# Attention's value product in three reduced products, and token places by a scan

## The chip, the cores and the metric

The kernel runs on one core of one Trainium2 chip. The metric is the device time of one execution in microseconds, the median of several runs. The engines named below are PE (TensorE, matrix products; PEld is its weight load), ACT (ScalarE), DVE (VectorE), POOL (GpSimd, here it issues the indirect DMAs) and SP (it issues the direct DMAs). Each engine takes its instructions in the order in which the program lists them, and waits at an instruction until the semaphores it names have their counts.

## The reference

```python
x = x + 0.5 * ffn(layernorm(x))      # x: 8 batches x 1024 tokens x 128
x = x + attn(layernorm(x))
x = x + 0.5 * ffn(layernorm(x))

# attn: hidden 256, one head
hid = silu(xn @ W_hidden + b_hidden); v, gate = hid[..., :256], hid[..., 256:]
qk = silu(xn @ W_qk + b_qk); q, k = scaled and shifted copies of qk
attn = square(relu(q @ k.T / 1024))
out = ((attn @ v) * gate) @ W_out + b_out

# ffn: 8 experts, the best 2 of them for each token, and a shared expert
scores = softmax(x @ gate_w.T); idx = top_k(scores + gate_b, 2)
y = sum over the two of scores * expert(x);  z = shared_expert(x)
```

## The kernel before

All of x lies in SBUF, 128 tokens x 1024 values for each of the 8 batches. The program is one list of slots, made by `schedule()`, and each engine walks the same list, doing its own part of every stage that stands in a slot. Stages are `prep` (for one batch before a feed-forward part: norm, logits of the router, shared expert, rank, and the place to which each token is scattered), `table`, `exp` (one tile of 256 gathered tokens through one expert), `comb` (gather the two results of each token and add them), `att` (the parts of attention of one batch but the two large products), `score` and `value`. In time: about 170 us of `prep` for the first feed-forward part, its expert tiles until about 410 us, then attention with the `prep` of the second feed-forward part woven in until about 890 us, then its expert tiles and the last `comb`.

In attention each batch has 16 slots. `ATT` gives the slot of each small stage relative to the batch's base. `score(b, m)` for m = 0 to 7 stands in slot 2m - 2, `value(b, m, s)` in slots 2m and 2m + 1 (s = 0, 1). So while batch b is in its slots 12 to 15, the stages of batch b + 1 with offsets from -4 to -1 stand there too (`make_q0` and `v0` in 12, `make_k0` in 13, `score` 0 in 14, `v1` and `make_k1` in 15). The `prep` of batch b of the second part starts in slot 5 of batch b + 1 and lasts 21 slots.

Score: PE multiplies one half of the queries with two blocks of 128 keys, by `product()` (lines 446 to 449): both operands are kept as a high and a low part of the type fp32r, and three products high-high, low-high, high-low are added. It fills a PSUM tile of 128 x 1024. ACT then does Relu into `ua` (L803) and Square of `ua` in place (L805), and counts `a_done`. Value: PE multiplies `vf` (v, plain 32-bit) with `ua` (plain 32-bit) in L607, two matmuls for each s, summed over m in the two halves of the bank `accs`.

The PSUM tile `rp[1]` is shared by everything else in attention that is 1024 wide, in this order over one period: `v1`, `third_a`, `first_a`, `gate0`, `gate1`, `rest`, `down`, `qk`, `v0`. Each takes it when the stage that reads the one before has freed it: `times_a` (DVE, L1016) for `first_a`, ACT's `silu_g0` and `silu_g1` (L791) for the gates, `times_b` (DVE, L1020) for `rest`. In the same way `logits` needs both halves of `xt_l` (DVE, L929), `score` 0 needs `make_k0` (DVE, L1175 to L1179), `down` needs `act_b` (ACT, L717) which needs `times_b`, and `value` of m = 0 and m = 4 needs `accs` freed by `times_g1` and `times_g0` (DVE, L1186).

The order within a slot is by stage for PE, with `score` last for ACT, and by `vector_order` for DVE, where a smaller key goes first: `exp` 0; `times_g0`, `times_g1`, the residuals, `times_a`, `shift`, `place` 1; other `att` and `prep` 2; `times_b` and the `prep` splits 3; `comb` 4. DVE has no `score` stage.

Places of the tokens: `prefix` (L507 to L515) counts for each token how many came before it at its expert. The order is by tile of tokens, then partition. One matmul with a triangle counts in the tile, one with ones adds the carry of earlier batches, and seven with ones (56, 48, ... 8 columns) add the earlier tiles. DVE writes `sel` (L975) and sums it over the tiles into `red` (L977).

Of the kernel before, what the change touches and what calls it, by code (L numbers as in the profile page):

```python
# [16 lines left out]
P = 128  # L17
# [24 lines left out]
K_ID, K_MARGIN, K_TRI, K_ONES, K_E, K_J = 0, P, P + E * E, 2 * P + E * E, 3 * P + E * E, 3 * P + E * E + E  # L42
NCONST = K_J + NTMAX

# [15 lines left out]
def make_groups():  # L60
    out, k = [], 0
    for f in range(2):
        tile = 0
        for batches in GROUPS[f]:
# [24 lines left out]
ATT = dict(stats=-21, rstd=-18, norm0=-13, norm1=-12, turn0=-11, scale0=-10, split0=-9, turn1=-9, scale1=-8, split1=-7,  # L89
           qk=-6, silu_qk=-5, make_q0=-4, v0=-4, make_k0=-3, silu_v0=-3, make_k1=-1, v1=-1, silu_v1=0, make_q1=1,  # L90
           gate0=3, silu_g0=4, gate1=4, silu_g1=5, times_g0=8, add_bias=-6, project0=9, residual0=10,
# [12 lines left out]
def schedule():  # L104
# [33 lines left out]
    for n, b in enumerate(first.batches):  # L138
        comb(EXP_START + first.n_tiles + EXP_LAG + 1 + 9 * n, b)
    base = EXP_START + len(TILES[0]) + 8  # L140
    for b in range(B):
# [49 lines left out]
def vector_order(stage):  # L191
    if stage[0] == "exp":
        return 0
    name = stage[2] if stage[0] in ("att", "prep") else ""
    if name in EARLY:
        return 1
    return 3 if name in LATE or stage[0] == "prep" and name in ("split0", "split1") else 4 if stage[0] == "comb" else 2

# [39 lines left out]
def build(nc, x, cols, consts, raw_a, last_a, raw_e, last_e, raw2, wsmall, bv_in, out):  # L238
    with ExitStack() as ctx:
# [56 lines left out]
        sel = sb("sel", [P, KT * E], F32R)  # L296
        red, carry = sb("red", [P, E]), sb("carry", [P, E], F32R)
        w12 = [sb(f"w12_{i}", [P, 2 * KT]) for i in range(2 * B)]
# [28 lines left out]
        top[0] = here  # L327
        ua = [sb(f"ua{k}", [P, N]) for k in range(2)]
        assert top[0] >= after

# [3 lines left out]
        def split(name, n):  # L334
# [8 lines left out]
        (axf, ax_l), (kf, k_l), (qf, q_l) = (split(k, N) for k in ("ax_l", "k_l", "q_l"))  # L343
        vf = sb("vf", [P, KT * HID])
        gate = [sb(f"gate{k}", [P, N]) for k in range(2)]
# [22 lines left out]
        norm, route, xsum, tabs = Tick(sem("norm")), Tick(sem("route")), Tick(sem("xsum")), Tick(sem("tabs"))  # L368
        xn_done, xna_done, xh_done, lg_done, sl_done = (sem(k) for k in ("xn_done", "xna_done", "xh_done", "lg_done", "sl_done"))
        sel_done, carry_done, idx_done, tab_done, row_done = (  # L370
            sem(k) for k in ("sel_done", "carry_done", "idx_done", "tab_done", "row_done"))
# [5 lines left out]
            sem(k) for k in ("axh_done", "axl_done", "kqf_done", "kqh_done", "kql_done"))  # L377
        a_done, av_done = sem("a_done"), sem("av_done")

# [31 lines left out]
        def x_batch(t, b):  # L411
            return t[b].rearrange("(p t) d -> p (t d)", p=P)

        def xn_no(i):
# [9 lines left out]
        def _(pe):  # L424
# [35 lines left out]
            def prep(i, name):  # L460
# [32 lines left out]
                elif name == "down":  # L493
                    pe.wait_ge(sa_done, i + 1)
                    pe.wait_ge(sb_done, i + 1)
                    if i == 0:
                        pe.wait_ge(w_hi, 3)
                    u = use["down", i] = take_rp(big)
                    for t in range(KT):
                        mm(tile(u.t, t), tile(sa, t), tile(sd, 0), start=True, stop=False)  # L500
                        last = mm(tile(u.t, t), tile(sbf, t), tile(sd, 1), start=False, stop=True)  # L501
                    last.then_inc(u.full, 1)
                elif name == "prefix":
                    first = b == group_of(i).batches[0]
# [151 lines left out]
        def _(act):  # L656
# [137 lines left out]
            def score(b, m):  # L794
# [15 lines left out]
        def _(dve):  # L810
# [93 lines left out]
            def prep(i, name):  # L904
# [65 lines left out]
                elif name == "select":  # L970
                    dve.wait_ge(route.sem, route.n)
                    if i:
                        before = use["prefix", i - 1]
                        dve.wait_ge(before.full, before.filled)
                    v.tensor_scalar(te(sel[:]), rk, 2.0, None, ALU.is_lt).then_inc(sel_done, 1)  # L975
                    dve.wait_ge(sel_done, i + 1)
                    v.tensor_reduce(red[:], sel[:].bitcast(F32).rearrange("p (t e) -> p e t", e=E), AX.X, ALU.add)\  # L977
                        .then_inc(*route.up())
                elif name == "place":
                    u = use["prefix", i]  # L980
                    dve.wait_ge(route.sem, route.n)
                    dve.wait_ge(u.full, u.filled)
                    v.scalar_tensor_tensor(posf[:], erow.unsqueeze(1).to_broadcast([P, KT, E]), float(g.stride),
                                           te(u.t[:, 0:KT * E]), ALU.mult, ALU.add).then_inc(u.free, 1)
                    if b == g.batches[0]:
                        if g.k:
                            before = use["count", g.k - 1]
                            dve.wait_ge(before.full, before.filled)
                        v.tensor_copy(carry[:], red[:]).then_inc(carry_done, 1)
                    else:  # L990
                        dve.wait_ge(carry_done, i)
                        v.tensor_tensor(carry[:], carry[:].bitcast(F32), red[:], ALU.add).then_inc(carry_done, 1)
                    dve.wait_ge(u.free, u.freed)
# [143 lines left out]
            def att(b, name):  # L1137
# [16 lines left out]
                elif name in ("split0", "split1"):  # L1154
# [44 lines left out]

            run(weights, prep, table, exp, comb, att, order=vector_order)  # L1200

# [189 lines left out]
```

## Time and profile before

| | us |
|---|---|
| runs | 1230.71, 1233.58, 1236.65; median 1233.58 |
| profiled execution | 1232.34 |
| its span, first to last instruction | 1230.3 |
| PE busy | 1040.1 (85%) |
| DVE busy | 742.5 (60%) |
| ACT busy | 550.2 (45%) |
| POOL busy | 501.3 (41%) |
| mean granted TensorE clock | 0.929 |

The span is what the profile lists; 2.0 us of the execution lie around it. Busy shares are averages over stages with different limits, so they don't say which engine a stage waits for. A matmul's record is longer than the time by which it holds up the next one, since matmuls are pipelined; the distance from one start to the next is the cost.

### The profile page before, as it was taken

The page shows a single profiled execution, that of the slowest core. Times are in us where ns is not written, and L with a number is a line of the kernel's source. Part 1 is how long each engine was busy: PE and PEld are TensorE (multiplying, and loading weights), DVE is VectorE, ACT ScalarE, POOL GpSimd, SP SyncE. Part 2 cuts the span into 40 slices and gives each one's busy share as a digit, 9 for nine tenths or more (in the row PEclk, how much of TensorE's full clock was granted, in tenths as well). Part 3 has the DMA queues.
Part 4 walks back from the last instruction along what each step waited for, and adds up shares of the span by engine and source line. Part 5 has one row for each costly group of instructions (what it writes and reads, how often), then busy time and mean ns, then how long its engine had stood idle before and what let it go on. Part 6 is the DMA issues. An engine that isn't in the chain of part 4 may idle for free.

```text
span 1230.3 us, 20503 instructions
## 1 busy us (share of the span) xinstructions
PE 1040.1 (85%) x6064; PEld 857.0 (70%) x6064; DVE 742.5 (60%) x2321; ACT 550.2 (45%) x948; POOL 501.3 (41%) x524
## 2 busy tenths in 40 slices
PE   2677599989998899999999999999979889999100
PEld 2566589989998666667676767666669789999000
DVE  5787777655676655867565748564465564576322
ACT  2221245556665454453545454444345555666000
POOL 1276544440675365504040404050413130576576
PEclk9787799999999999999999999999989999999555
DMA  9211223343553111100000101110113233565222
GB/s 368 78 48 46 95 74 101 100 145 104 147 157 102 48 43 39 35 5 31 3 33 1 35 1 39 48 35 1 34 50 98 80 110 112 149 179 155 81 85 73
DMA packets 74282, 97.41 MB, mean 79 GB/s; under 512 B 14273, under 2 KB 62402, under 8 KB 73794
## 3 DMA queue, kind: packets, MB, share of 16 engines
q1 hardware_dynamic: 57794, 62.53, 15.6%
q0 software_dynamic: 16384, 33.59, 9.6%
q8 instruction: 54, 0.88, 0.3%
q14 instruction: 50, 0.41, 0.1%
HBM read 46.77 MB, written 49.28 MB: 78 GB/s over the span
## 4 chain that ended last, share of the span: by engine, by line
PE 75%; DVE 9%; issue 6%; POOL 5%; DMA 2%; ACT 2%; SPq 1%; POOLq 0%; DVEq 0%; ACTq 0%
PE accs L607 18%; PE rp L447 6%; PE rp L449 5%; PE rp L448 5%; POOL yg L1247 5%; PE rp L557 4%; PE rp L558 4%; PE rp L559 4%; PE m L453 3%; PE accs L574 3%; PE rp L500 3%; PE accs L575 3%; PE rp L501 3%; PE accs L453 3%; PE rp L547 3%
## 5 line engine op out<-in xcount | busy, mean ns | idle before, releaser
L1223 POOL DMA_INDIRECT xs<-xn,idx x256 | 253.7, 991 | 481.3 <-DVE idx L1001 407.6
L1247 POOL DMA_INDIRECT yg<-ys,row x256 | 244.0, 953 | 241.9 <-DMA ys<-yo 137.8
L607 PE MATMUL accs<-ua,vf 128*128 128x512 f32 x512 | 236.3, 593 | 0.0
L607 PEld LDWEIGHTS accs<-ua,vf 128*128 128x128 f32 x512 | 95.6, 190 | 82.3 <-issue 75.7
L1100 DVE TENSOR_TENSOR es_l<-rp,es_h 128x256 fp32r<-128x256 f32 x156 | 65.9, 422 | 128.1 <-ACT u L740 120.0
L803 ACT ACTIVATE ua<-rp 128x1024 f32<-128x1024 f32 x64 | 65.5, 1023 | 142.9 <-PE rp L449 134.5
L557 PE MATMUL rp<-wb,es_h 128*128 x312 | 116.7, 374 | 6.1 <-issue 5.4
L1129 DVE SCALAR_TENSOR_TENSOR X<-yg,w,X 128x128 f32<-128x128 f32 x256 | 78.5, 348 | 68.1 <-DMA yg<-ys,row 65.9
L733 ACT ACTIVATE es_h<-rp 128x256 fp32r<-128x256 f32 x156 | 59.7, 383 | 98.3 <-PE rp L559 91.8
L558 PE MATMUL rp<-wb,es_l 128*128 x312 | 102.4, 328 | 0.0
L559 PE MATMUL rp<-wb,es_h 128*128 x312 | 102.2, 328 | 0.0
L1111 DVE TENSOR_TENSOR u<-rp,u 128x352 f32<-128x352 f32 x156 | 81.9, 525 | 21.1 <-ACT u L740 4.5
L500 PE MATMUL rp<-sd,sa 128*128 128x128 f32 x256 | 55.8, 303 | 28.9 <-ACT sbf L717 17.7
L748 ACT ACTIVATE ht<-accs 128x512 f32<-128x512 f32 x91 | 54.4, 598 | 53.4 <-PE m L575 33.3
L758 ACT ACTIVATE hs<-u 128x352 f32<-128x352 f32 x156 | 76.4, 490 | 1.3 <-DVE u L1111 1.3
L547 PE MATMUL rp<-const,xld 128*128 128x128 f32 x312 | 61.9, 281 | 15.8 <-DVE sbf L1020 5.4
L574 PE MATMUL accs<-wd,ht 128*128 x364 | 72.5, 282 | 1.0 <-ACT ht L748 1.0
L575 PE MATMUL accs<-wd,ht 128*128 x364 | 72.2, 281 | 0.0
L740 ACT ACTIVATE u<-rp 128x352 f32<-128x352 f32 x156 | 71.5, 458 | 0.8 <-PE rp L559 0.8
L805 ACT ACTIVATE ua<-ua 128x1024 f32<-128x1024 f32 x64 | 67.8, 1059 | 2.0
L557 PEld LDWEIGHTS rp<-wb,es_h 128*128 128x128 f32 x312 | 60.2, 193 | 11.4 <-issue 11.4
L500 PEld LDWEIGHTS rp<-sd,sa 128*128 128x128 f32 x256 | 44.9, 217 | 31.9 <-issue 31.4
(189 smaller groups left out, 2419.1 us busy)
## 6 DMA issues: line engine op xcount, KB each, us to landing
xld<-xs SPq DMA_DIRECT2D x156, 128.0 KB
ys<-yo SPq DMA_DIRECT2D x156, 128.0 KB
X<-x SPq DMA_DIRECT2D x8, 512.0 KB, 16.2
xs<-xn,idx POOLq DMA_INDIRECT x256
xs<-zero SPq DMA_DIRECT2D x32, 128.0 KB
yg<-ys,row POOLq DMA_INDIRECT x256
out<-X SPq DMA_DIRECT2D x16, 256.0 KB
xs<-zero SPq DMA_DIRECT2D x4, 896.0 KB, 14.8
```

The source lines that it names most:

```text
L500: mm(tile(u.t, t), tile(sa, t), tile(sd, 0), start=True, stop=False)
L547: last = nc.tensor.transpose(u.t[:, at:at + P], tile(xld[n % 4], k), ident)
L557: mm(o, xh, wb[:, bass.ds(w, UP)], start=True, stop=False)
L558: mm(o, xl, wb[:, bass.ds(w, UP)], start=False, stop=False)
L559: last = mm(o, xh, wb[:, bass.ds(w + W_UL, UP)], start=False, stop=True)
L574: mm(tile(u.t, k), tile(ht[n % 2], 2 * k), wd[:, bass.ds(w + W_A, D)], start=True, stop=False)
L575: last = mm(tile(u.t, k), tile(ht[n % 2], 2 * k + 1), wd[:, bass.ds(w + W_B, D)], start=False, stop=True)
L607: last = mm(acc[k].t, vf[:, cut], half(ua[m % 2], s), start=(j == 0), stop=(j == KT - 1))
L1111: v.tensor_tensor(u3[n % 3][:], pair(u.t, 0, H), u3[n % 3][:], ALU.mult).then_inc(u.free, 1)
L1129: last = v.scalar_tensor_tensor(xtile(b, t), yg[:, at % 4, q, j, :], w12[i][:, j * KT + t:j * KT + t + 1], xtile(b, t), ALU.mult, ALU.add)
L1223: gp.indirect_dma_start(out=xs[g.k], out_offset=at, in_=tile(xn[xn_no(i)], t), in_offset=None)\
L1247: gp.indirect_dma_start(out=yg[:, at % 4, q, j, :], out_offset=None, in_=ys[g.k], in_offset=place)\
```

## The change

Three things. The value product is made like the score: `vf` gets a high and a low part (`split_v0`, `split_v1` on DVE: a copy to fp32r, then a subtraction in place), and so does the squared score (a second Square on ACT writes the high part `a_h`; a new DVE stage `score` subtracts it from `ua` in place, giving `a_l`, and counts `al_done`, for which `value` now waits). Each 32-bit matmul of L607 becomes a `product()` of three. The places: `sel` is laid out by expert and tile, DVE scans it along the tiles (the scan starts anew at each expert), and one matmul with ones takes the place of seven; `red` is gone, its sum is the last column of the scan. In the slots: attention starts 3 slots later after the experts' tiles, `make_q1` goes from offset 1 to 2, and DVE's `score` has key 2.5 in `vector_order`, so that it stands behind the `att` and `prep` stages with keys 1 and 2 and ahead of `times_b`, the `prep` splits and `comb`.

```diff
-           qk=-6, silu_qk=-5, make_q0=-4, v0=-4, make_k0=-3, silu_v0=-3, make_k1=-1, v1=-1, silu_v1=0, make_q1=1,
+           qk=-6, silu_qk=-5, make_q0=-4, v0=-4, make_k0=-3, silu_v0=-3, split_v0=-2, make_k1=-1, v1=-1, silu_v1=0, split_v1=1, make_q1=2,
...
-    base = EXP_START + len(TILES[0]) + 8
+    base = EXP_START + len(TILES[0]) + 11
...
+    if stage[0] == "score":
+        return 2.5
...
-                    mm(u.t[:, 0:KT * E], tri[:], sel[:], start=True, stop=False)
+                    mm(u.t[:, 0:KT * E], tri[:], by_tile(sel), start=True, stop=False)
...
-                    for t in range(KT - 1):
-                        last = mm(u.t[:, (t + 1) * E:KT * E], ones[:],
-                                  sel[:, t * E:(t + 1) * E].unsqueeze(1).to_broadcast([P, KT - 1 - t, E]),
-                                  start=False, stop=(t == KT - 2))
+                    pe.wait_ge(upto_done, i + 1)
+                    last = mm(u.t[:, 0:KT * E], ones[:], by_tile(upto), start=False, stop=True)
...
-                    pe.wait_ge(a_done, 8 * b + m + 1)
+                    pe.wait_ge(al_done, 8 * b + m + 1)
                     if h == 0 and jj % 2 == 0:
-                        u = use["v", b, jj // 2]
-                        pe.wait_ge(u.free, u.freed)
+                        pe.wait_ge(vl_done, 2 * b + jj // 2 + 1)
...
-                    last = mm(acc[k].t, vf[:, cut], half(ua[m % 2], s), start=(j == 0), stop=(j == KT - 1))
+                    last = product(acc[k].t, v_h[:, cut], v_l[:, cut], half(a_h[m % 2], s), half(a_l[m % 2], s),
+                                   start=(j == 0), stop=(j == KT - 1))
...
+                act_fn(a_h[m % 2][:], ua[m % 2][:], ACT.Square)
                 act_fn(ua[m % 2][:], ua[m % 2][:], ACT.Square).then_inc(a_done, 1)
...
-                    v.tensor_reduce(red[:], sel[:].bitcast(F32).rearrange("p (t e) -> p e t", e=E), AX.X, ALU.add)\
-                        .then_inc(*route.up())
+                    v.tensor_tensor_scan(upto[:], const[:, K_STEP:K_STEP + KT * E], sel[:].bitcast(F32), 0.0,
+                                         ALU.mult, ALU.add).then_inc(upto_done, 1)
...
+                elif name in ("split_v0", "split_v1"):
+                    q = int(name[-1])
+                    cut = slice(q * N, (q + 1) * N)
+                    u = use["v", b, q]
+                    dve.wait_ge(u.free, u.freed)
+                    v.tensor_copy(v_h[:, cut], vf[:, cut]).then_inc(vh_done, 1)
+                    dve.wait_ge(vh_done, 2 * b + q + 1)
+                    low(v_l[:, cut], vf[:, cut], v_h[:, cut]).then_inc(vl_done, 1)
...
-            run(weights, prep, table, exp, comb, att, order=vector_order)
+            def score(b, m):
+                dve.wait_ge(a_done, 8 * b + m + 1)
+                low(a_l[m % 2][:], ua[m % 2][:], a_h[m % 2][:]).then_inc(al_done, 1)
+
+            run(weights, prep, table, exp, comb, att, score, order=vector_order)
```

## Rows read from the trace of the kernel before

**Rows 1.** Windows: width, busy PE, PEld, DVE, ACT, POOL, granted clock, DMA, GB/s
```profile
624.00:687.00 63.00, 63.00 (x289) 43.72 (x288) 38.08 (x125) 28.96 (x32) 16.57 (x17) 1.00 0.06 18
...
772.00:775.00 3.00, 3.00 (x8) 2.34 (x7) 2.32 (x7) 1.42 (x2) 0.00 (x0) 0.50 0.39 131
...
900.00:912.00 12.00, 8.13 (x42) 5.99 (x41) 9.18 (x23) 5.82 (x12) 0.00 (x0) 0.99 0.12 34
```

**Rows 2.** The page's chain that ended last, by line
```profile
PE accs L607 18%; PE rp L447 6%; PE rp L449 5%; PE rp L448 5%; POOL yg L1247 5%; PE rp L557 4%; PE rp L558 4%; PE rp L559 4%; PE m L453 3%; PE accs L574 3%; PE rp L500 3%; PE accs L575 3%; PE rp L501 3%; PE accs L453 3%; PE rp L547 3%
```

**Rows 3.** Timeline of PE, slots 12 and 13: start us, us, instruction
```profile
692.64 0.47 PE L447 MATMUL rp<-q_h,k_h 128*128 128x512 f32 x1
...
694.10 1.88 PE L607 MATMUL accs<-ua,vf 128*128 128x512 f32 x4
...
697.70 1.88 PE L607 MATMUL accs<-ua,vf 128*128 128x512 f32 x4
699.42 0.60 PE L453 MATMUL m<-const,xn 128*128 128x128 f32 x4
```

**Rows 4.** Timeline of PE, slots 6 to 8 of the same period
```profile
672.89 0.92 PE L513 MATMUL m<-sel,ones 128*128 128x56 f32 x7
673.67 1.96 PE L607 MATMUL accs<-ua,vf 128*128 128x512 f32 x4
...
677.29 0.39 PE L500 MATMUL rp<-sd,sa 128*128 128x128 f32 x2
...
680.86 3.60 PE L607 MATMUL accs<-ua,vf 128*128 128x512 f32 x8
```

**Rows 5.** The instructions of one line (L977): durations ns min, median, max, starts
```profile
L977 DVE TENSOR_REDUCE red<-sel x16: 268/273/293, 47.7 to 966.1; 128x8 f32<-128x64 f32 x16
```

**Rows 6.** Timeline of DVE; brackets: idle before, and what ended it
```profile
638.35 0.69 DVE L929 TENSOR_TENSOR xt_l<-m,xt_h 128x512 fp32r<-128x512 f32 x1 [1.71 <-ACT xt_h L690]
638.96 0.54 DVE L1175 TENSOR_SCALAR k_lf<-xn,col 128x512 f32<-128x512 f32 x1
...
658.76 1.22 DVE L1016 TENSOR_TENSOR sa<-rp,sa 128x1024 f32<-128x1024 f32 x1 [2.41 <-PE rp L449]
...
673.92 0.22 DVE L983 SCALAR_TENSOR_TENSOR posf<-const,m 128x64 f32<-128x64 f32 x1 [1.81 <-PE m L513]
...
674.77 0.42 DVE L1161 CAST ax_h<-ax_lf 128x512 fp32r<-128x512 f32 x1
...
686.89 1.22 DVE L1197 TENSOR_TENSOR X<-X,col 128x1024 f32<-128x1024 f32 x1
...
696.13 0.64 DVE L830 BATCH_NORM_AGGREGATE mv<-st 128x2 f32<-128x6 f32 x8
...
699.02 0.17 DVE L851 SCALAR_TENSOR_TENSOR ri<-t,ri 128x8 f32<-128x8 f32 x1
...
700.68 0.69 DVE L929 TENSOR_TENSOR xt_l<-m,xt_h 128x512 fp32r<-128x512 f32 x1 [1.50 <-ACT xt_h L690]
```

**Rows 7.** Timeline of ACT and PE at the start of attention
```profile
416.22 1.02 ACT L803 ACTIVATE ua<-rp 128x1024 f32<-128x1024 f32 x1 [8.15 <-DMA ys<-yo]
...
417.30 0.80 PE L447 MATMUL rp<-q_h,k_h 128*128 128x512 f32 x1 [4.18 <-ACT ua L803]
```

**Rows 8.** Timeline of ACT
```profile
661.79 1.27 ACT L791 ACTIVATE gate<-rp,col 128x512 f32<-128x512 f32 x2 [4.10 <-PE rp L449]
662.95 1.06 ACT L713 ACTIVATE sa<-sa 128x1024 f32<-128x1024 f32 x1
...
694.30 1.02 ACT L803 ACTIVATE ua<-rp 128x1024 f32<-128x1024 f32 x1 [0.78 <-PE rp L449]
695.36 1.06 ACT L805 ACTIVATE ua<-ua 128x1024 f32<-128x1024 f32 x1
```

**Rows 9.** Timeline of PE, two places where it had waited
```profile
769.40 0.25 PE L478 MATMUL m<-gw,xt_h 128*128 128x16 f32 x1 [0.23 <-DVE xt_l L929]
...
899.75 0.50 PE L447 MATMUL rp<-xt_h,wb 128*128 128x512 f32 x1 [2.05 <-DVE u L1111]
```

More of the change, by code:

```diff
@@ L42 @@
 K_ID, K_MARGIN, K_TRI, K_ONES, K_E, K_J = 0, P, P + E * E, 2 * P + E * E, 3 * P + E * E, 3 * P + E * E + E
-NCONST = K_J + NTMAX
+K_STEP = K_J + NTMAX
+NCONST = K_STEP + KT * E
 class Group:
@@ L296, in build @@
         sel = sb("sel", [P, KT * E], F32R)
-        red, carry = sb("red", [P, E]), sb("carry", [P, E], F32R)
+        upto = sb("upto", [P, KT * E], F32R)
+        carry = sb("carry", [P, E], F32R)
         w12 = [sb(f"w12_{i}", [P, 2 * KT]) for i in range(2 * B)]
@@ L328, in build @@
         ua = [sb(f"ua{k}", [P, N]) for k in range(2)]
+        top[0] = here
+        a_l = [sb(f"a_l{k}", [P, N], F32R) for k in range(2)]
         assert top[0] >= after
@@ L343, in build @@
         (axf, ax_l), (kf, k_l), (qf, q_l) = (split(k, N) for k in ("ax_l", "k_l", "q_l"))
-        vf = sb("vf", [P, KT * HID])
+        (vf, v_l), v_h = split("v_l", KT * HID), sb("v_h", [P, KT * HID], F32R)
+        a_h = [sb(f"a_h{k}", [P, N], F32R) for k in range(2)]
         gate = [sb(f"gate{k}", [P, N]) for k in range(2)]
@@ L369, in build @@
         xn_done, xna_done, xh_done, lg_done, sl_done = (sem(k) for k in ("xn_done", "xna_done", "xh_done", "lg_done", "sl_done"))
+        upto_done = sem("upto_done")
         sel_done, carry_done, idx_done, tab_done, row_done = (
@@ L377, in build @@
             sem(k) for k in ("axh_done", "axl_done", "kqf_done", "kqh_done", "kql_done"))
-        a_done, av_done = sem("a_done"), sem("av_done")
+        a_done, al_done, vh_done, vl_done, av_done = (sem(k) for k in ("a_done", "al_done", "vh_done", "vl_done", "av_done"))
         use = {}
@@ L412, in x_batch, with by_tile @@
             return t[b].rearrange("(p t) d -> p (t d)", p=P)
+        def by_tile(t):
+            return t[:].rearrange("p (e t) -> p t e", e=E)
         def xn_no(i):
@@ L974, in prep @@
                         dve.wait_ge(before.full, before.filled)
-                    v.tensor_scalar(te(sel[:]), rk, 2.0, None, ALU.is_lt).then_inc(sel_done, 1)
+                    v.tensor_scalar(by_tile(sel), rk, 2.0, None, ALU.is_lt).then_inc(sel_done, 1)
                     dve.wait_ge(sel_done, i + 1)
-                    v.tensor_reduce(red[:], sel[:].bitcast(F32).rearrange("p (t e) -> p e t", e=E), AX.X, ALU.add)\
-                        .then_inc(*route.up())
+                    v.tensor_tensor_scan(upto[:], const[:, K_STEP:K_STEP + KT * E], sel[:].bitcast(F32), 0.0,
+                                         ALU.mult, ALU.add).then_inc(upto_done, 1)
                 elif name == "place":
                     u = use["prefix", i]
-                    dve.wait_ge(route.sem, route.n)
+                    dve.wait_ge(upto_done, i + 1)
                     dve.wait_ge(u.full, u.filled)
+                    red = upto[:].bitcast(F32).rearrange("p (e t) -> p e t", e=E)[:, :, KT - 1]
                     v.scalar_tensor_tensor(posf[:], erow.unsqueeze(1).to_broadcast([P, KT, E]), float(g.stride),
@@ L988, in prep @@
                             dve.wait_ge(before.full, before.filled)
-                        v.tensor_copy(carry[:], red[:]).then_inc(carry_done, 1)
+                        v.tensor_copy(carry[:], red).then_inc(carry_done, 1)
                     else:
                         dve.wait_ge(carry_done, i)
-                        v.tensor_tensor(carry[:], carry[:].bitcast(F32), red[:], ALU.add).then_inc(carry_done, 1)
+                        v.tensor_tensor(carry[:], carry[:].bitcast(F32), red, ALU.add).then_inc(carry_done, 1)
                     dve.wait_ge(u.free, u.freed)
@@ L1374 @@
     consts = np.concatenate([np.eye(P, dtype=np.float32), np.repeat(margin, P, axis=0),
-                             np.triu(np.ones((P, P), np.float32), 1), np.ones((P, P), np.float32),
+                             np.triu(np.ones((P, P), np.float32), 1) - 1, np.ones((P, P), np.float32),
                              np.repeat(np.arange(E, dtype=np.float32).reshape(1, E), P, axis=0),
-                             np.repeat(np.arange(NTMAX, dtype=np.float32).reshape(1, NTMAX), P, axis=0)], axis=1)
+                             np.repeat(np.arange(NTMAX, dtype=np.float32).reshape(1, NTMAX), P, axis=0),
+                             np.tile((np.arange(KT) > 0).astype(np.float32), (P, E))], axis=1)
     wo = arr(L0_attn_W_out).reshape(2, P, D).transpose(1, 0, 2).reshape(P, 2 * D)
```

## The prediction

> **What bounds the kernel now.** I read three views. First the windows. In a window over one period of attention (one batch, 16 slots) PE is busy from end to end at full clock, while DVE has 38.08 of 63.00 us and ACT 28.96 [rows 1]. Second, the chain that ended last: its largest line is the value product, 18% [rows 2]. So in attention PE is the bound, and a shorter value product would shorten it one for one, as long as PE stays the bound. Third, the timelines of the three engines, for what the new work would queue behind. There the reader should see the starts, not the lengths: a group of four L607 records (two 32-bit matmuls, each recorded twice) holds PE from 697.70 to 699.42, 1.72 us. A score is six fp32r matmuls of the same width and goes from 692.64 to 694.10, 1.46 us, or 0.23 to 0.24 each; I take 0.232 [rows 3].
>
> **The change, part by part.**
>
> *Value product.* Four records (1.72) become six fp32r matmuls, 6 x 0.232 = 1.39 us. That saves 0.33 us for each `value(b, m, s)`, and there are 8 x 8 x 2 = 128: -42.2 us on PE. It cannot be more.
>
> *Prefix.* Seven small matmuls take 673.67 - 672.89 = 0.78 us, 0.11 each [rows 4]; six go, 0.67 us. Seven of the 16 batches have theirs in full attention slots: -4.7 us. The other nine I value at -1.3 us (two lie among expert tiles; elsewhere PE waits for DVE next). No row shows a scan of 64 columns. The sum of 64 that it replaces takes 0.273 us [rows 5]; a scan at that price changes nothing, at the 0.69 us of a 512-wide pass [rows 6] it would cost 16 x 0.42 = 6.7 us. A 64-wide instruction is far nearer to the first, so 0.
>
> *Start of attention.* ACT's first Relu waits 8.15 us for the last store of expert results, and PE 4.18 us for ACT [rows 7]. The cause is DVE's copy of the last tile, which stands behind attention's small work. With attention three slots later the copy comes first. Next late is then the chain `qk`, `make_q0`, `make_k0`, score, low part. I estimate -5 us; bounds 0 and -8.
>
> *New DVE and ACT work.* The low part of the score is a 1024-wide subtraction in SBUF: the nearest row, the bias add, has 1.22 us; the next piece starts some 0.07 ahead of a record's end (638.35 + 0.69 against 638.96), so 1.15 [rows 6]. 64 of them are 74 us. A `split_v` is a 1024-wide cast (0.42 for 512, so about 0.7) and such a subtraction: 1.85 us, 16 times, 30 us. The second Square is 1.06 [rows 8], 64 times 68 us. A period is 62.3 us long (the same piece starts at 638.35 and at 700.68 [rows 6]). In it DVE goes from 38 to about 51 us and ACT from 29 to 37.5. Neither is full, so by busy time alone this is hidden under PE's 56 us. But these are queues, and the hidden cost is in their order.
>
> *The waits.* PE leaves a score at 694.10 and Relu starts at 694.30; then Relu 1.06, Square 1.06, Square 1.06 [rows 3, 8]: `a_done` comes 3.4 us after the score. DVE's low part waits for that, and everything listed behind it on DVE waits too. That DVE keeps its order is in the rows: `xt_l` idles 1.71 us for ACT, and only then does `k_lf` start, whose input had long been there [rows 6]. I went through one period of the new list. PE blocks have their times from starts: value 1.39, score and other six-matmul blocks (`first_a`, gates) 1.39, `v0` 697.70 - (694.10 + 1.72) = 1.88, a turn about 0.4 (a record of 0.60 less its overlap), `down` 680.86 - 677.29 = 3.57 [rows 3, 4]. DVE: `make_k0` 0.54 + 0.42 + 0.69 = 1.65, `times_a` and `times_b` 1.15 effective, `rstd` 696.13 to 699.19 = 3.06 [rows 6]. Six places stall PE:
>
> 1. Score 0 waits for `make_k0`, queued behind the low part of score 7. From score 7's end: 3.4 + 1.15 + `xt_l` 0.63 + 1.65 = 6.8; PE has value, `v0`, value, turn = 5.1. Stall 1.7, in 7 periods: 11.9.
> 2. `logits` waits for `xt_l`, behind `split_v0`, `rstd` and low part 0: 1.85 + 3.06 + 1.15 + 0.63 = 6.7 from `make_k0`; PE has score, two values, `v1` = 6.1. Stall 0.6, 6 times: 3.6.
> 3. `gate0` waits for `times_a` (it frees `rp[1]`), behind low part 2: 3.4 + 1.15 + 1.15 = 5.7; PE has value, `first_a`, value = 4.2. Stall 1.5, 6 times: 9.0.
> 4. `rest` waits for `silu_g1`, which on ACT stands behind `silu_g0` 1.16, `act_a` 1.06 and three activations of score 3 instead of two [rows 8]: 6.7 from the end of `gate0`; PE has 6.0. Stall 0.7, 6 times: 4.2.
> 5. `down` waits for `act_b` (1.05), behind `times_b` (1.15), behind low part 4: from the end of `rest` 1.39 + 3.4 + 1.15 + 1.15 + 1.05 = 8.1; PE has two scores, two values, prefix, turn = 6.4. Stall 1.7, 6 times: 10.2.
> 6. `value` 4 waits for `times_g0`, behind `place` (673.92 to 674.77, 0.85 [rows 6]), `split0` 1.07 and half an `rstd` 2.0: with its own 1.2, 5.1 from the end of `times_b`; PE has 4.6. Stall 0.5, 6 times: 3.0.
>
> Together 41.9 us. Two smaller ones: `comb` of the second group shares DVE with the first batches, +2 (estimate: two adds of about 1.2 us that fall into a full chain), and the last scores of batch 7, which have little PE work between them, +1.4.
>
> *The clock.* In the period with a PE wait of 0.23 us ahead of `logits` [rows 9] the clock was 0.50 from 772 to 775 [rows 1], that is 1.2 GHz instead of 2.4, for about 3.2 us, which costs 1.6 us. Before it fell PE had run the 16-column `logits`. Stall 2 is such a wait, longer, in 6 periods: +9.6. After the other stalls I take no fall: PE once waited 2.05 us up to 899.75 [rows 9] and the clock from 900 to 912 was 0.99 [rows 1].
>
> **Sum.** -42.2 - 4.7 - 1.3 - 5 + 41.9 + 3.4 + 9.6 = +1.7 us. On the profiled execution's 1232.3 us that is 1234; the median is 1.2 us above that execution, inside the spread of the runs. I forecast 1234, own range 1227 to 1240. A whole period would go from 62.3 to 62.3 - 6.0 + 6.7 + 1.6, about 64.6 us, and the gain comes back at the edges: batches 0, 1 and 7 have only some of the stalls.
>
> **The rivals.**
>
> *The stalls are half as long (faster).* Each is a difference of two sums of 4 to 8 us, and an error of 0.5 us in each takes away 37 x 0.5 = 19 us; with the clock held too, 29. For it: DVE and ACT stay under 85% busy, and PE's other work is long. Against: in four of the six the 3.4 us of ACT are fixed. Time: about 1209, from 1180 (no stall at all, no fall of the clock: 1232.3 - 53.2 + 1) to 1227.
>
> *The clock falls after the long stalls too (slower).* Stalls 1, 3 and 5 are 19 waits of 1.5 us or more; at 1.6 us each +30, at half of them +15: 1249 to 1264. It decides when more than five of them are followed by a stretch at 0.50. For it: 772 to 775; against: 900 to 912 [rows 1]. The Trainium skill (TensorE: Matmul & The Clock Gate, section Part 1: The HAM clock gate) says that half clock is the default state, which activity releases, and (section HAM oscillation) that a wait in each turn of a loop brings it back in each turn. By that rule all 19 would count. The trace agrees for the one place and not for the other.
>
> *DVE's chain is longer than walked (slower).* If each low part comes 0.5 us later (a slower in-place subtraction, waits for gathers ahead of it), the 37 stalls grow by 19 us: 1252.
>
> **How the numbers follow.** Stalls and gain cancel: 0.37. Shorter stalls: 0.29. Clock: 0.23. Longer chain: 0.11. What a measurement of this kernel can tell from no change is about 0.5%, 6.2 us, so under 1227.4 is faster and over 1239.7 slower. The likeliest case lies inside almost whole; the first rival is faster, the other two slower, with a little of each within: faster 0.30, same 0.38, slower 0.32. The range 1211 to 1250 leaves out the best of the first rival and the worst of the second.
>
> **What would show it.** Right: in a middle period PE waits for `k_l`, `sa`, `gate`, `sbf` and `accs` at the six places, some 7 us in all; starts of the value matmuls are 0.23 us apart; the period stays near 62 to 65 us; the clock is 0.50 behind `logits`. Wrong: PE still full and periods near 57 us (then 1190 or less), or PE idle 10 us or more in a period with DVE waiting on `a_done` most of that time.

## The result, and the profile after

| | us |
|---|---|
| before, on the same chip | 1232.14 (1229.56 to 1236.65, 4 runs) |
| after | 1265.15 (1263.59 to 1267.16, 4 runs) |
| ratio | 1.0265, 95% interval 1.0229 to 1.0301 |
| profiled execution after, its span | 1267.16, 1265.2 |
| busy after: PE, DVE, ACT | 1013.5 (80%), 843.1 (67%), 608.0 (48%) |

The change made the kernel 33.0 us slower. The forecast was 1234 and its range ended at 1250. One run among all the experiments, 1395.49 us in number 10 at a mean granted clock of 0.722 where the others have 0.91 to 0.94, was in a slower state and is left out of that number's median.

First the windows of after: one middle period and three short stretches in it (width, busy PE, PEld, DVE, ACT, POOL, granted clock, DMA, GB/s).

```profile
634.00:699.00 65.00, 59.15 (x311) 49.28 (x310) 49.58 (x134) 35.90 (x41) 18.01 (x16) 0.97 0.05 17
663.00:666.00 3.00, 3.00 (x9) 2.38 (x9) 1.44 (x5) 0.51 (x1) 0.00 (x0) 0.55 0.00 0
679.00:682.00 3.00, 3.00 (x13) 2.48 (x14) 2.93 (x12) 1.37 (x3) 0.00 (x0) 1.00 0.00 0
697.00:700.00 3.00, 3.00 (x29) 3.00 (x28) 2.79 (x17) 2.97 (x4) 2.39 (x3) 1.00 0.16 49
```

Before, PE had no idle time in such a window [rows 1]. Now it is idle for 5.85 of 65 us, although no engine is full: DVE has 49.58, ACT 35.90. That points to order and not to load; experiment 4 tests it. The chain that ended last, by engine before, then by engine and by line after:

```profile
PE 75%; DVE 9%; issue 6%; POOL 5%; DMA 2%; ACT 2%; SPq 1%; POOLq 0%; DVEq 0%; ACTq 0%
```
```profile
PE 59%; DVE 16%; issue 10%; ACT 8%; POOL 4%; DMA 2%; SPq 1%; POOLq 0%; DVEq 0%; ACTq 0%
PE rp L459 5%; PE rp L461 4%; PE rp L460 4%; POOL yg L1271 4%; PE rp L567 4%; PE rp L569 4%; PE rp L568 3%; PE accs L584 3%; PE accs L585 3%; PE rp L512 3%; PE accs L465 3%; PE m L465 3%; PE accs L459 2%; PE rp L557 2%; PE rp L513 2%
```

The value product, 18% before [rows 2], is now `accs` of L459 at 2%, and its two other lines are below the list; the work of DVE now makes 16% of the chain and that of ACT 8%, where it was 9% and 2%. The matmuls themselves are as quick as forecast, 0.23 from start to start where a 32-bit one took 0.86, half of the 1.72 for two [rows 3]:

```profile
667.30 0.40 PE L459 MATMUL accs<-a_h,v_h 128*128 128x512 f32 x1
667.54 0.39 PE L460 MATMUL accs<-a_h,v_l 128*128 128x512 f32 x1
667.77 0.39 PE L461 MATMUL accs<-a_l,v_h 128*128 128x512 f32 x1
```

Who makes PE wait is told by the waits of PE over nearly all of attention, 440 to 900 (us in total, times, longest):

```profile
PE accs L459 <- DVE gate L1206: 10.5, 6, 4.2
PE rp L459 <- DVE k_l L867: 9.9, 7, 2.9
PE rp L512 <- ACT sbf L727: 9.0, 5, 1.9
PE rp L459 <- DVE sa L1028: 8.5, 6, 1.4
PE m L490 <- DVE xt_l L940: 8.2, 6, 5.7
PE rp L459 <- ACT gate L801: 3.5, 6, 1.0
PE m L465 <- DVE xt_l L940: 2.6, 6, 0.4
PE rp L641 <- DVE cnt L1047: 0.5, 1, 0.5
```

They sum to 52.7 us. Before, the same stretch has one wait of 0.23 ahead of `logits` [rows 9], and two of 0.94 and 2.05 near its end (up to 891.28 and 899.75), when the last value product is done. DVE itself waits for ACT's second Square, as the groups of DVE by line show (busy, mean ns, then idle before and its releaser):

```profile
L867 DVE TENSOR_TENSOR a_l<-ua,a_h 128x1024 fp32r<-128x1024 f32 x57 | 69.9, 1226 | 96.6 <-ACT ua L816 96.5
```

That is 57 low parts of 1.23 us, and 96.5 us in which DVE stands at them while everything listed behind waits too. One such place in a middle period, in the timeline of DVE:

```profile
715.96 1.23 DVE L867 TENSOR_TENSOR a_l<-ua,a_h 128x1024 fp32r<-128x1024 f32 x1 [1.50 <-ACT ua L816]
717.11 0.68 DVE L940 TENSOR_TENSOR xt_l<-m,xt_h 128x512 fp32r<-128x512 f32 x1
717.71 0.54 DVE L1195 TENSOR_SCALAR k_lf<-xn,col 128x512 f32<-128x512 f32 x1
718.28 0.50 DVE L1197 CAST k_h<-k_lf 128x512 fp32r<-128x512 f32 x1
718.82 0.69 DVE L867 TENSOR_TENSOR k_l<-k_lf,k_h 128x512 fp32r<-128x512 f32 x1
```

Low part 7 waits 1.50 and takes 1.15; then come `xt_l` and `make_k0`, for which PE waits 0.43 (up to 717.94) and 1.00 (up to 719.57). That is the forecast's first stall, place and all.

The periods, from the first `times_g` of a batch to that of the next (its starts on DVE). Differences are safer than starts, because the same work ahead of attention ends up to some 4 us apart between executions (first score at 413.34 in after, at 409.12 in experiment 9, whose programs are equal up to there).

| period | 0 | 1 | 2 | 3 | 4 | 5 | 6 |
|---|---|---|---|---|---|---|---|
| before | 51.0 | 61.7 | 61.4 | 62.3 | 62.4 | 64.4 | 60.8 |
| after | 58.4 | 68.9 | 63.8 | 65.3 | 65.2 | 73.9 | 63.7 |
| experiment 3, no low part of the score | 47.0 | 56.9 | 56.2 | 57.2 | 57.2 | 66.3 | 56.2 |
| experiment 4, low part a slot later | 51.3 | 60.5 | 57.3 | 57.4 | 57.3 | 66.2 | 56.2 |
| experiment 9, `times_g0` a slot earlier | 54.7 | 64.0 | 63.1 | 64.7 | 64.8 | 72.2 | 64.8 |

The middle periods 3 and 4 came out near the forecast: 65.2 to 65.3, where 64.6 was said. That is in part luck: the waits and the gain of the product were each some 0.8 smaller than forecast, and the two misses cancel. Periods 0, 1 and 5 are 7 to 9.5 us longer than before. For periods 0 and 1, PE and then DVE of batch 1 in after:

```profile
498.23 0.40 PE L461 MATMUL rp<-q_l,k_h 128*128 128x512 f32 x1
502.82 0.74 PE L459 MATMUL accs<-a_h,v_h 128*128 128x512 f32 x1 [4.20 <-DVE gate L1206]
```
```profile
497.18 1.22 DVE L867 TENSOR_TENSOR a_l<-ua,a_h 128x1024 fp32r<-128x1024 f32 x1 [1.96 <-ACT ua L816]
498.32 0.42 DVE L1173 CAST ax_h<-ax_lf 128x512 fp32r<-128x512 f32 x1
498.78 0.69 DVE L867 TENSOR_TENSOR ax_l<-ax_lf,ax_h 128x512 fp32r<-128x512 f32 x1
499.39 0.63 DVE L841 BATCH_NORM_AGGREGATE mv<-st 128x2 f32<-128x6 f32 x8
...
501.31 0.17 DVE L862 SCALAR_TENSOR_TENSOR ri<-t,ri 128x8 f32<-128x8 f32 x1
501.39 1.28 DVE L1206 TENSOR_TENSOR gate<-accs,gate 128x512 f32<-128x512 f32 x2
```

Value 4 needs `times_g0` (L1206). Ahead of it on DVE stand low part 4, a split and the root of the norm. In a middle period the same chain costs PE 0.26 us, because PE has `rest` and `down` of `prep` to do in the meantime; `down` (L512 and L513) ends just ahead of value 4:

```profile
696.72 0.46 PE L512 MATMUL rp<-sd,sa 128*128 128x128 f32 x2 [1.77 <-ACT sbf L727]
...
700.79 0.47 PE L459 MATMUL accs<-a_h,v_h 128*128 128x512 f32 x1 [0.26 <-DVE gate L1206]
```

In batches 0 and 1 there is no `prep` that far, so PE has nothing, and waits 3.37 (batch 0, up to 444.40) and 4.20. Period 5 has a wait of 5.73 for `xt_l` (up to 797.69), which stands behind the some 25 small instructions of `table`.

### The profile page after: what moved, and what is told of

It is laid out like the page before. It is cut to its first block, busy times and chain, and to the rows that moved or that the text cites. A ratio compares the mean times of both kernels' runs of the same rounds, so it can differ in the third digit from the quotient of the medians.

```text
span 1265.2 us, 20983 instructions
## 1 busy us (share of the span) xinstructions
PE 1013.5 (80%) x6224; PEld 905.6 (72%) x6224; DVE 843.1 (67%) x2417; ACT 608.0 (48%) x1012; POOL 518.8 (41%) x524
## 4 chain that ended last, share of the span: by engine, by line
PE 59%; DVE 16%; issue 10%; ACT 8%; POOL 4%; DMA 2%; SPq 1%; POOLq 0%; DVEq 0%; ACTq 0%
PE rp L459 5%; PE rp L461 4%; PE rp L460 4%; POOL yg L1271 4%; PE rp L567 4%; PE rp L569 4%; PE rp L568 3%; PE accs L584 3%; PE accs L585 3%; PE rp L512 3%; PE accs L465 3%; PE m L465 3%; PE accs L459 2%; PE rp L557 2%; PE rp L513 2%
## 5 line engine op out<-in xcount | busy, mean ns | idle before, releaser
L1247 POOL DMA_INDIRECT xs<-xn,idx x256 | 263.5, 1029 | 494.3 <-DVE idx L1013 420.7
L1271 POOL DMA_INDIRECT yg<-ys,row x256 | 251.8, 984 | 246.2 <-DMA ys<-yo 130.0
L867 DVE TENSOR_TENSOR a_l<-ua,a_h 128x1024 fp32r<-128x1024 f32 x64 | 78.4, 1226 | 105.5 <-ACT ua L816 105.5
L459 PE MATMUL accs<-a_h,v_h 128*128 128x512 f32 x256 | 103.4, 404 | 11.3 <-DVE gate L1206 10.5
L461 PE MATMUL accs<-a_l,v_h 128*128 128x512 f32 x256 | 101.4, 396 | 0.0
L460 PE MATMUL accs<-a_h,v_l 128*128 128x512 f32 x256 | 101.4, 396 | 0.0
L512 PE MATMUL rp<-sd,sa 128*128 128x128 f32 x256 | 60.6, 325 | 40.9 <-ACT sbf L727 28.7
L512 PEld LDWEIGHTS rp<-sd,sa 128*128 128x128 f32 x256 | 48.5, 236 | 45.8 <-issue 45.8
L557 PE MATMUL rp<-const,xld 128*128 128x128 f32 x312 | 61.4, 279 | 18.1 <-DVE u L1123 5.7
```

Of the source, the lines that this page charges most:

```text
L459: mm(o, ah, bh, start=start, stop=False)
L460: mm(o, al, bh, start=False, stop=False)
L461: return mm(o, ah, bl, start=False, stop=stop)
L557: last = nc.tensor.transpose(u.t[:, at:at + P], tile(xld[n % 4], k), ident)
L1247: gp.indirect_dma_start(out=xs[g.k], out_offset=at, in_=tile(xn[xn_no(i)], t), in_offset=None)\
L1271: gp.indirect_dma_start(out=yg[:, at % 4, q, j, :], out_offset=None, in_=ys[g.k], in_offset=place)\
```

## The experiments

Times beside each are medians; "before" is the kernel before on the same chip.

**1. The scan alone, in the kernel before.**

```diff
-                    for t in range(KT - 1):
...
+                    pe.wait_ge(upto_done, i + 1)
+                    last = mm(u.t[:, 0:KT * E], ones[:], by_tile(upto), start=False, stop=True)
...
+                    v.tensor_tensor_scan(upto[:], const[:, K_STEP:K_STEP + KT * E], sel[:].bitcast(F32), 0.0,
+                                         ALU.mult, ALU.add).then_inc(upto_done, 1)
```

> The kernel before with the places by the scan alone. Theory A (the loss is made by DVE's order in attention: what PE needs stands behind low parts that wait for ACT, and behind the adds of comb; the clock falls after the waits): the scan is worth what six small matmuls in seven attention slots are worth, so 1226 to 1232 us. Theory B (the scan or its strided operands hold up routing, and part of the +33 us comes from there): 1237 us or more.

1225.24 against 1234.49, ratio 0.9922 (0.9893 to 0.9952). The middle period goes from 62.3 to 61.7. The groups of DVE by line in this kernel show the scan's price:

```profile
L981 DVE TENSOR_TENSOR_SCAN upto<-const,sel 128x64 fp32r<-128x64 f32 x16 | 4.7, 292 | 0.5
```

0.292 us, against 0.273 for the sum [rows 5]: nearly free, as forecast, and this part of the change is a gain. The time lies 0.8 us below the range expected. Of the 9.5 us between the two profiled spans, 5.2 lie in the seven periods of attention; most of the rest lies behind them, where PE was at half clock for 91 us instead of 103. No run shows whether the scan makes that.

**2. The later start alone, in the kernel before.**

```diff
-           qk=-6, silu_qk=-5, make_q0=-4, v0=-4, make_k0=-3, silu_v0=-3, make_k1=-1, v1=-1, silu_v1=0, make_q1=1,
+           qk=-6, silu_qk=-5, make_q0=-4, v0=-4, make_k0=-3, silu_v0=-3, make_k1=-1, v1=-1, silu_v1=0, make_q1=2,
...
-    base = EXP_START + len(TILES[0]) + 8
+    base = EXP_START + len(TILES[0]) + 11
```

> The kernel before with attention three slots later and make_q1 one slot later, nothing else. Theory A: within 5 us of the kernel before, 1227 to 1237 us. Theory C (the later start costs, since attention's first stages no longer overlap the last expert tiles): 1240 us or more.

1230.72 against 1234.49, 0.9959 (0.9936 to 0.9983). PE at the start of attention:

```profile
414.43 0.79 PE L447 MATMUL rp<-q_h,k_h 128*128 128x512 f32 x1 [3.92 <-DVE k_l L856]
```

The wait of 4.18 for ACT [rows 7] is gone, and one of 3.92 for `make_k0` has come, which before was 0.78. The start gains nothing in the trace. What is won there lies in period 5 (62.8 for 64.4): the wait ahead of `logits` is the same as before [rows 9], but the half clock of 772 to 775 [rows 1] did not come, so 1.6 us is what that fall had cost:

```profile
770.95 0.25 PE L478 MATMUL m<-gw,xt_h 128*128 128x16 f32 x1 [0.24 <-DVE xt_l L929]
```
```profile
771.00:781.00 10.00, 10.00 (x53) 7.56 (x54) 3.22 (x8) 3.92 (x5) 0.00 (x0) 1.00 0.28 93
```

The profiled spans differ by 0.2 us alone; where the rest of the 3.8 us of the medians lies, no trace shows.

**3. No low part of the score** (the third product takes the high part a second time, PE waits for `a_done` instead of `al_done`, and DVE does not subtract; all other work is done).

```diff
-                    last = product(acc[k].t, v_h[:, cut], v_l[:, cut], half(a_h[m % 2], s), half(a_l[m % 2], s),
+                    last = product(acc[k].t, v_h[:, cut], v_l[:, cut], half(a_h[m % 2], s), half(a_h[m % 2], s),
...
-                low(a_l[m % 2][:], ua[m % 2][:], a_h[m % 2][:]).then_inc(al_done, 1)
+                pass
```

> The kernel after without DVE's low part of the score (64 subtractions and their waits); the third product takes the high part again, so the sum is that of the high parts of the score alone in its third term. PE and ACT do all they did. Theory A: the waits of gate0, down, value 4, score 0 and logits on DVE go, the wait of rest on ACT stays; 1190 to 1210 us. Theory D (three products and a second Square cost more than the rows said): 1240 us or more.

1196.81 against 1234.49, 0.9695 (0.9677 to 0.9713). PE's waits from 440 to 900, the first two rows:

```profile
PE m L490 <- DVE xt_l L940: 4.6, 1, 4.6
PE rp L459 <- ACT gate L801: 3.6, 6, 1.0
```

Of the six stalls, that of `rest`, which waits for ACT's `silu_g1`, is left whole; of the others there remain the wait of 4.59 behind the table and one of 1.45 for `times_g1` (up to 460.57). So the 64 subtractions, with DVE's waits for them, make the rest. `rest`'s stall does not need them, but ACT's second Square is not shown to make it alone: in experiment 4 that Square is done too, and the stall is there once (0.97).

**4. The same work, the low part one slot later on DVE.**

```diff
+            at(base + b * ATT_PERIOD + SCORE[m] + 1, "low", b, m)
...
-    if stage[0] == "score":
+    if stage[0] == "low":
         return 2.5
```

> The kernel after with DVE's low part of score m one slot later, behind that slot's att and prep stages, so that DVE no longer waits for ACT ahead of times_a, make_k0, times_b and split1. All work is done. Theory A (order): most of the stalls go, 1195 to 1225 us. Theory E (DVE has simply too much work, whatever its order, 38 + 13 us in a period that PE would fill with 56): 1250 us or more.

1209.18 against 1234.49, 0.9795 (0.9777 to 0.9814). DVE does the same work as in after, and the period falls from 65.3 to 57.4. Its window:

```profile
609.00:666.00 57.00, 56.74 (x311) 47.94 (x311) 49.55 (x136) 35.97 (x41) 18.07 (x16) 1.00 0.06 19
```

PE is idle for 0.26 us. DVE's busy time is that of after (49.55 to 49.58), with 8 us less to do it in. This settles that order made most of the loss, and it is the fastest version that does all the work.

**5. The adds of `comb` in batches 4 to 7 of the first part narrowed to one column** (the rest of the add is left out).

```diff
+                        n = 1 if 4 <= i < B else D
+                        last = v.scalar_tensor_tensor(xtile(b, t)[:, 0:n], yg[:, at % 4, q, j, 0:n], w12[i][:, j * KT + t:j * KT + t + 1],
+                                                      xtile(b, t)[:, 0:n], ALU.mult, ALU.add)
```

> The kernel after with DVE's adds of comb for batches 4 to 7 of the first part narrowed from 128 columns to one; their waits for the gathers stay, so most of those columns of x lack the experts' part. Theory F (in batches 0 to 2 these adds stand on DVE ahead of times_g, make_k0 and the low parts, and that is the +7 us of each of batches 0 and 1): 10 to 18 us less than the kernel after, 1247 to 1255 us. Theory G (the waits of DVE for ACT and for the gathers make these two batches long, the adds themselves do not): less than 4 us gained.

1261.64 against 1234.34, 1.0249 (1.0208 to 1.029). Period 0 goes from 58.4 to 54.9, period 1 only to 68.0. Batch 0's waits for `times_g0` and `times_g1` shrink (3.37 to 2.84, 2.11 to 0.99), batch 1's stays. `comb` is part of the trouble in period 0 and hardly of that in period 1; the larger size that theory F gave it was missed. The 3.5 us by the medians are of the size of theory G, and lie inside the spread of the runs (1257.87 to 1267.49).

**6. The table one slot later and behind `xt_l`.**

```diff
-TABLE = [1, 6]
+TABLE = [1, 7]
...
+    if stage[0] == "table":
+        return 3.5
```

> The kernel after with table one slot later and behind the splits on DVE, so that xt_l of split1 no longer stands behind the table's some 20 small instructions. All work is done. Theory F: the 5.73 us wait of logits in batch 5 goes to 1 us or less and the 10 us at half clock with it; 6 to 10 us less than the kernel after, 1255 to 1259 us. Rival: the table's time only moves to another wait; within 3 us of the kernel after.

1265.72 against 1234.34, 1.0271 (1.0244 to 1.0298). The wait for `xt_l` is gone, and PE has another in its place:

```profile
788.62 0.58 PE L643 MATMUL rp<-ws_h,ax_h 128*128 128x256 f32 x1 [3.89 <-DVE cnt L1049]
```

`v1` takes the PSUM tile that holds the count, which the table's first instruction reads. In the profiled execution period 5 is 68.6 instead of 73.9, and the half clock in it lasts 3.4 us instead of 10, but that execution (1260.09) is the shortest of five, and the median does not move. Inconclusive on the few us; the wait changed its place.

**7. Ten extra matmuls of 512 columns ahead of three waits for `times_g`.**

```diff
+                    if jj == 0 and (b, h) in ((0, 1), (1, 0), (1, 1)):
+                        pe.wait_ge(m1.free, m1.uses)
+                        for k in range(10):
+                            mm(m1.t, k_h[:, 0:P], half(q_h, 0), start=True, stop=True)
```

> The kernel after with ten more matmuls of 512 columns, whose result nobody reads, ahead of the waits of value 4 in batch 0 and of value 0 and value 4 in batch 1 (3.4, 2.1 and 4.2 us, filled with 2.3 us). Theory H (the clock falls because PE stands idle there, and each fall costs about 1.6 us): the stretches at half clock at 444 and 502 us go; 3 to 5 us less than the kernel after. Rival (the half clock runs under waits for DVE and costs nothing): the same time as the kernel after, within 2 us.

1264.94 against 1234.34, 1.0249 (1.0216 to 1.0282). The three waits shrink to 0.97, nothing and 1.80. The half clock at 444 is gone, that at 502 is still there (500 to 503), and others came: by windows of 1 us from 400 to 930, 54.1 us at half clock in all, against 44.4 in after. The expected gain is not there, and since the clock was not held over all, the run does not say what the falls cost.

**8. Three edits on number 4 at once** (the table as in number 6; the root of the norm, `rstd`, at offset -17 instead of -18 and behind the low part; `comb` of the second group later).

```diff
-        comb(base + 3 + 9 * n, b)
+        comb(base + 5 + 10 * n, b)
...
+    if stage[0] == "att" and stage[2] == "rstd":
+        return 2.7
```

> The low part one slot later, the table behind the splits and one slot later, attention's rstd one slot later behind the low part, and the adds of comb two slots later and 10 slots apart instead of 9. All work is done. Theory A and F (DVE's order decides): 1190 to 1202 us, below the run with the low part alone moved (1209). Rival (the rest of the waits only moves on): 1206 us or more.

1220.53 against 1234.34, 0.989 (0.9857 to 0.9923): worse than number 4. DVE, then POOL:

```profile
572.05 1.27 DVE L1148 SCALAR_TENSOR_TENSOR X<-yg,w,X 128x128 f32<-128x128 f32 x4 [14.02 <-DMA yg<-ys,row]
```
```profile
543.16 1.00 POOL L1254 DMA_INDIRECT xs<-xn,idx  x1 [25.11 <-DVE idx L1020]
...
564.46 0.96 POOL L1254 DMA_INDIRECT xs<-xn,idx  x1 [0.31 <-issue]
565.72 0.97 POOL L1278 DMA_INDIRECT yg<-ys,row  x1 [0.30 <-issue]
```

The last gathers of `comb` now stand on POOL behind the 16 scatters of the first `prep`, which hold it from 543.16 to 565.72. DVE stands at the add for 14.02 us and the low parts behind it. That is the loss: period 2 is 75.1, where number 4 has 57.3, and the other periods are within 2.3 us of number 4's.

**9. `times_g0` one slot earlier, in the changed kernel**, so that its key 1 puts it ahead of the split and the root.

```diff
-           gate0=3, silu_g0=4, gate1=4, silu_g1=5, times_g0=8, add_bias=-6, project0=9, residual0=10,
+           gate0=3, silu_g0=4, gate1=4, silu_g1=5, times_g0=7, add_bias=-6, project0=9, residual0=10,
```

> The changed kernel with times_g0 one slot earlier (offset 7 for 8), so that on DVE, where its key is 1, it stands ahead of prep's split0 and rstd; all work is done. Theory I (cover): in batches 0 and 1, where PE has no matmuls of prep behind score 4, value 4 waits 3.37 and 4.20 us for times_g0, because low part 4, a split and the root or a comb add stand ahead of it; in the middle batches the same wait is 0.3. By it the waits at 444 and 502 shrink to about 1 us each, those of the middle batches go, batch 0 comes from 58.4 to about 56 and batch 1 from 68.9 to about 66, and the time from 1265 to 1255 to 1260. Theory J (the time is DVE's, and what goes ahead delays the rest): split0 and root come 1.2 us later, the wait moves to what they feed, and the time stays at 1262 to 1268.

1256.47 against 1234.26, 1.018 (1.0163 to 1.0197), which is 8.7 us less than after (22.2 above its own before, where after is 33.0 above). DVE in batch 1, beside the rows of after above:

```profile
491.26 1.23 DVE L867 TENSOR_TENSOR a_l<-ua,a_h 128x1024 fp32r<-128x1024 f32 x1 [1.96 <-ACT ua L816]
492.40 1.28 DVE L1206 TENSOR_TENSOR gate<-accs,gate 128x512 f32<-128x512 f32 x2
```

`times_g0` follows the low part directly, and PE's wait there is 1.13 instead of 4.20; the half clock behind it is gone. Batch 0's wait goes only from 3.37 to 2.30, where about 1 was expected, and the half clock behind it stays. Periods 0 and 1 fall by 3.7 and 4.9. So what stood ahead of `times_g0` on DVE is shown to make a good part of these waits, and the rival, that the wait only moves, falls. That it costs so much because cover is missing is read from the comparison with the middle batches (0.26); no run put cover there.

**10. Numbers 4 and 9 together.**

> The changed kernel with the low part of the score one slot later on DVE and times_g0 one slot earlier. With the low part later, 1209 us were measured, and three waits of value 4 for times_g0 of 1.1 to 1.2 us and one of 0.7 were left in batches 0, 1, 2 and 7. Theory I: these four go, the clock falls less often behind them, and the time is 1200 to 1206. Theory J: split0 and root come later, and the time is 1207 to 1212.

1220.16 against 1234.26, 0.9882 (0.9862 to 0.9902): slower than number 4 by 11 us, and neither of the two theories. DVE in a middle period, then PE:

```profile
670.82 1.29 DVE L1209 TENSOR_TENSOR gate<-accs,gate 128x512 f32<-128x512 f32 x2 [2.21 <-PE accs L464]
...
675.94 1.22 DVE L870 TENSOR_TENSOR a_l<-ua,a_h 128x1024 fp32r<-128x1024 f32 x1
```
```profile
677.21 0.50 PE L462 MATMUL accs<-a_h,v_h 128*128 128x512 f32 x1 [1.03 <-DVE a_l L870]
```

With low part 4 in slot 7, `times_g0` stands ahead of it there. DVE waits 2.21 for value 3 to end, and low part 4 comes after that and the split and the root. PE waits 1.0 for it in each middle period. Of the 14.2 us between the two profiled spans, 9.0 lie in the seven periods; the rest was not followed. The same edit took a stall away in one order and made one in the other.

**11. Number 10 with the table behind `xt_l`.**

> As the one before, and DVE's table (some 25 small instructions, 746.55 to 752.69 in the kernel with the low part later) behind xt_l in its slot instead of ahead of it. The one wait of logits for xt_l of 4.59 us goes; what can take its place is v1, which waits for the count that the table's first instruction reads. Theory K: that first instruction is about 1 to 2 us later than now and 2 to 4 us are won, 1198 to 1204. Theory L: v1 waits as long as logits did, and the time is that of the kernel without this edit, within 1 us.

1219.23 against 1234.26, 0.9879 (0.985 to 0.9907). The wait of 4.59 for `xt_l` went; 0.90 for the count and 3.42 for `times_g` in that period took its place. The time is 0.9 us below number 10's: theory L by the time, though most of the wait went to `times_g` and not to `v1`.

## Why the prediction was wrong, step by step

*The six stalls.* Place and releaser were right for all six. By size, from the waits of after:

| stall | forecast, each | middle period | forecast, all | measured, 440 to 900 |
|---|---|---|---|---|
| score 0 behind `make_k0` | 1.7 | 1.0 | 11.9 | 9.9 |
| `logits` and its transposes behind `xt_l` | 0.6 | 0.9 | 3.6 | 10.8, of it 5.7 by the table |
| gate0 behind `times_a` | 1.5 | 1.4 | 9.0 | 8.5 |
| `rest` behind `silu_g1` | 0.7 | 0.5 | 4.2 | 3.5 |
| `down` behind `act_b` | 1.7 | 1.8 | 10.2 | 9.0, a sixth of 2.25 at 900.62 |
| value behind `times_g` | 0.5 | 0.3 | 3.0 | 10.5 |

In a middle period they make 5.9 us, where 6.7 was forecast.

*The step that failed* is "the gain comes back at the edges: batches 0, 1 and 7 have only some of the stalls". It took fewer stages for fewer stalls. But the sixth stall, forecast at 0.5, is small in the middle because `prep` has PE busy; where `prep` is absent it was 3.37 and 4.20 us, and value 0 of batch 1 waited 2.11 for `times_g1` (up to 476.56). The first stall, too, was 2.93 and 2.10 us at the first two places, where a middle period has 1.0. So periods 0 and 1 became 7.4 and 7.2 us longer, where a gain was forecast. (Period 0: three waits, 8.4 us, and two falls of the clock, 3.4, less 4.6 for the product, make 7.2.) Experiment 9 takes 1.07 and 3.07 of the 3.37 and 4.20 away by DVE's order alone. The cover had been named for the middle, and the question what the stall costs without it was not asked for the edges.

*The start*, -5 (0 to -8), was its upper bound, 0: PE's waits there are 4.18 + 0.78 before and 3.90 + 0.87 after. The forecast named the chain that is late next and did not price what stands ahead of `make_k0` on DVE. Experiment 2 shows it without the rest of the change.

*The table* in period 5 was not in the list: 5.7 us of wait, and a long stretch at half clock that begins in it (below).

*The value product* was sized a little too high. In experiment 4 a middle period is 57.4, of it 0.26 idle, so PE needs 57.1, 5.2 less than before; the prefix makes 0.6 of it (experiment 1), so the product makes 4.6, or 0.29 us for each of the 16 values of a period, where 0.33 was forecast. Over 128 values that is -37 instead of -42. The prefix in a middle period (0.6 for 0.67) and the scan were right; the whole of that part won 9.3 us when it ran alone (5.9 to 13.2 by the interval of experiment 1), where 6.0 was forecast.

*The clock.* By windows of 1 us from 400 to 930 the time at half clock went from 13.6 to 44.4 us. Of the six waits ahead of `logits`, four were followed by a fall, as 661.10 with 0.55 from 663 to 666. The price of one, 1.6 us, was right (experiment 2, period 5), though there the same wait was followed by none. What was not right is where the falls came: the windows of after show eleven stretches, and four of them are behind `logits`. At that price, half of the time at half clock, they cost (44.4 - 13.6) / 2 = 15.4, where 9.6 was forecast. Four kernels with the same matmuls bear the price out. Their windows over the seven periods, after, then experiments 9, 4 and 10:

```profile
443.00:902.20 459.20, 406.27 (x2073) 339.18 (x2074) 349.43 (x944) 246.65 (x272) 142.24 (x130) 0.96 0.07 23
```
```profile
437.70:886.00 448.30, 400.07 (x2059) 333.58 (x2059) 347.09 (x928) 244.99 (x270) 138.37 (x128) 0.97 0.08 23
```
```profile
439.90:846.10 406.20, 393.01 (x2075) 330.57 (x2074) 349.73 (x944) 248.65 (x273) 143.67 (x128) 0.98 0.08 25
```
```profile
440.50:855.70 415.20, 393.42 (x2064) 329.73 (x2063) 348.62 (x926) 247.78 (x273) 143.81 (x126) 0.98 0.08 25
```

PE's busy time is 406.3, 400.1, 393.0 and 393.4 us, with 37.5, 30.7, 17.1 and 17.1 us at half clock in them: about 13 us more for 20 us more at half clock. The last two differ by 8.6 us in idle time and not in busy time. So the falls made PE's work longer. Whether PE would have waited longer instead without them, no run shows.

*The rivals.* That the clock falls after the long stalls too: of the 19 stalls named there, three were (465.19, 566.73 and 835.92); behind the others the clock stayed at 1.00, as after 678.94 (wait 1.41) and 696.72 (1.77) in the windows above. It did not decide, though its time, 1249 to 1264, is the nearest to the measured one; that is luck. The rule of the Trainium skill (TensorE: Matmul & The Clock Gate, section HAM oscillation — how this bites in real kernels), by which a wait in each turn of a loop brings half clock back in each turn, is told there of a loop that waits for DMA for some 3 to 5 us. The 19 waits here are 0.9 to 2.9 us long, so the prediction was wrong to count all of them by that rule, and most of them were not followed by a fall. The shorter stalls did not decide either, nor DVE's longer chain: the low part took 1.23 as a record and 1.15 by starts, as forecast.

*The sum again, with what was measured*: value -37, prefix -4 (seven batches of 0.6), start 0, waits 52.7 + 2.25 + 2.22 (one ahead of 920.01, for `xt_l`) = 57.2, clock +15.4: about +32, against 33.0 by the medians and 34.9 between the two profiled spans. The same shows without the list: from before to after PE's busy time fell by 26.6 us (1040.1 to 1013.5), and its idle time grew by 61.5. What stays open: alone, the prefix and the later start won 9.3 and 3.8 us by the medians, more than these terms; if they did so in the changed kernel too, some 10 us have no name. By terms, of the 31 us that the forecast missed the stalls are 12, the clock 6, the value product and the start 5 each.

## What to carry to other kernels

When work is added to an engine that is half idle, ask where in its queue it stands and what it waits for. Here the kernel with the same 64 subtractions takes 1265 us when they stand in one slot and 1209 in the next, because the first order made the engine stand at a wait with urgent work behind it. When a stall is costed with its cover, cost it again for every batch in which the cover is absent, the first, the second and the last. And move one stage at a time: the edit that won 9 us in one order lost 11 in the other.

## What was not expected of the hardware

The clock stayed at 1.00 behind 16 of the 19 waits of stalls 1, 3 and 5, up to the one of 2.25 us ahead of 900.62, but fell behind three of 0.5 us ahead of `logits`. The wait of 0.23 there was followed by a fall before, and the same wait of 0.24 in experiment 2 by none. It fell for about 3.4 us each time, but for about 10 from 796 to 806, which began 1.4 us ahead of the end of the wait of 5.73. A scan of 64 columns costs 0.29 us, a three-operand pass of the same width 0.22 [rows 6]. The Trainium skill (DVE: opcode table, instruction layouts, handler registers and perf-mode slots, section 6. Datapath and trigger behaviour) says that the scan runs at half throughput; at this width the difference is 0.07 us.
